# A two-layer decoder on one core: another order of turns for two samples, and other places for filler matmuls

## The diff under test

It gives four of the five engines another order of turns between the streams (SyncE's stays) and another table of fillers. No step is added, removed or altered, and each stream's own order of steps stays. The fillers number 163 at 72 steps before, and 162 at 71 steps after. On ScalarE the first stream's last step had nine steps of the second behind it and now has two; on VectorE it had 31 and now has four. The strings of three engines are cut here to their first and last lines.

```diff
@@ -36,57 +36,55 @@
 TURNS = {
     "tensor":
-        "a12 b1 a6 b1 a1 b1 a1 b1 a13 b4 a1 b5 p1 a2 b2 a2 b1 a24 b1 a3 b1 a2 b1 a2 b1 a1 b1 a1 b1 a1 b4 a1 b1 a1 b2 "
...
-        "a1 b1 a2 b2 a2 b1 a2 b1 a1 b1 a1 b1 a1 b1 a2 b1 a1 b3 a3 b3 a2 b1 a1 b2 a1 b10 a1 b1 a1 b1 a1 b2 a2 b1 a2 "
-        "b2 a5 b3 a5 b1 a1 b1 a1 b3 a1 b6 a1 b12 a1 b2 a1 b21",
+        "a12 b1 a6 b1 a1 b1 a1 b1 a13 b4 a1 b3 p1 a2 b4 a3 b1 a7 b1 a19 b1 a2 b1 a2 b1 a1 b1 a1 b2 a1 b1 a1 b2 a1 b3 "
...
+        "b10 a1 b1 a1 b1 a2 b1 a1 b1 a2 b1 a1 b1 a2 b1 a1 b1 a1 b1 a2 b1 a1 b2 a1 b1 a2 b3 a2 b2 a2 b9 a1 b3 a2 b1 "
+        "a1 b2 a1 b1 a1 b1 a1 b1 a5 b3 a3 b1 a3 b1 a1 b6 a1 b3 a1 b12 a1 b1 a1 b22",
     "vector":
-        "a6 p1 a5 p1 a17 b1 a1 b1 a3 p1 a13 b1 a1 b1 a1 b1 a1 b2 a1 b1 p1 b1 a1 p1 a2 b1 a1 b1 a2 b2 a4 b2 p3 a1 b1 "
...
-        "a3 b1 a2 b1 a1 b1 a1 b1 a2 b2 a1 b3 a1 b3 a1 b3 a4 b10 a1 b3 a1 b6 a1 b1 a1 b2 a2 b4 a2 b1 a1 b2 a1 b3 a1 "
-        "b31",
+        "a7 p1 a20 b2 a5 p2 a14 b1 a1 b2 a2 b1 p1 a1 p1 b3 a1 p1 b2 a1 b1 a1 b3 a5 p1 b1 a2 b1 p1 a1 b1 a1 b2 p1 a1 "
...
+        "a1 b2 a2 b2 a3 b2 a1 b3 a3 b1 a1 b1 a1 b2 a2 b2 a1 b1 a1 b1 a2 b1 a4 b4 a4 b1 a2 b1 a1 b1 a1 b1 a2 b3 a1 b6 "
+        "a1 b1 a4 b11 a2 b3 a1 b3 a3 b6 a1 b2 a2 b1 a1 b2 a1 b32 a1 b4",
     "scalar":
-        "a7 p1 a5 p2 a3 b1 a3 p3 a2 p1 a2 p2 a3 p3 a3 p1 a1 p1 b1 a2 b1 p1 a2 b1 a1 p1 b3 p1 b3 a2 b2 a10 b3 a6 b2 "
...
-        "a1 b1 a2 b4 a1 b13 a1 b1 a1 b3 a1 b1 a1 b10 a1 b8 a2 b2 a3 b1 a1 b2 a1 b3 a1 b2 a1 b2 a5 b1 a1 b2 a1 b1 a5 "
-        "b1 a1 b3 a8 b1 a4 b3 a4 b1 a2 b2 a2 b2 a2 b1 a1 b8 a1 b6 a5 b1 a2 b10 a1 b12 a1 b9",
+        "a7 p3 a2 p2 a6 p1 b1 a3 p2 a2 p1 a1 p2 a2 p1 a2 p1 b1 a3 p1 a3 b1 p1 a1 p2 a1 b1 a1 b1 a1 b5 a1 b2 a7 b3 a2 "
...
+        "b2 a1 b2 a1 b1 a2 b6 a1 b9 a1 b2 a1 b1 a1 b3 a1 b9 a1 b12 a4 b2 a2 b2 a1 b3 a1 b1 a5 b2 a1 b1 a2 b2 a6 b4 "
+        "a8 b1 a2 b1 a2 b2 a4 b1 a2 b2 a2 b2 a2 b1 a1 b10 a1 b1 a3 b2 a3 b2 a1 b22 a1 b7 a1 b2",
     "gpsimd":
-        "a7 b2 a2 b1 a2 b1 a1 b1 a1 b1 a1 b1 a4 b4 a1 b1 a3 b1 a1 b3 a2 b2 a3 b4 a4 b1 a4 b1 a1 b2 a1 b2 a1 b4 a2 b1 "
-        "a1 b3 a1 w1 b2 a1 b1 a4 b9 a2 b2",
+        "a7 b2 a5 b1 a1 b4 a5 b3 a1 b1 a2 b2 a2 b4 a2 b1 a2 b4 a3 b1 a4 b1 a2 b1 a1 b1 a1 b1 a1 b6 a2 b1 a1 b1 w1 b2 "
+        "a1 b1 a4 b1 a1 b9 a2 b2",
 KEEP = {
-    "self.product2 0 0": 1, "perf.score2.0 0 0": 1, "perf.score3.0 0 0": 1, "quant.turn0 0 0": 3,
-    "quant.row1 0 0": 1, "quant.hidden0 0 0": 1, "quant.hidden1 0 0": 2, "quant.hidden4 0 0": 2,
-    "quant.hidden5 0 0": 3, "quant.hidden6 0 0": 3, "quant.hidden7 0 0": 1, "quant.topT 0 0": 4,
-    "quant.row2 0 0": 4, "cross.q1 0 1": 1, "cross.turn0 0 1": 1, "cross.score2 0 1": 1, "cross.score3 0 1": 2,
-    "cross.turn2 0 1": 1, "cross.product2 0 1": 3, "sign.xT0 0 1": 3, "sign.early 0 1": 3, "perf.xT1 0 1": 1,
-    "perf.score2.1 0 1": 1, "perf.score3.1 0 1": 1, "mlstm.head6 0 1": 1, "quant.hidden5 0 1": 1,
-    "quant.hidden7 0 1": 4, "quant.taps7 0 1": 4, "quant.topT 0 1": 3, "quant.row2 0 1": 2, "self.product2 1 0": 1,
-    "cross.xT1 1 0": 1, "sign.xT0 1 0": 1, "sign.early 1 0": 1, "sign.xT1 1 0": 2, "perf.fk.0 1 0": 3,
-    "perf.state.0 1 0": 3, "perf.score0.0 1 0": 4, "perf.score3.0 1 0": 2, "perf.spread.0 1 0": 1,
-    "perf.fk.1 1 0": 4, "perf.ft.1 1 0": 4, "perf.score0.1 1 0": 3, "perf.spread.1 1 0": 4, "perf.out0 1 0": 3,
-    "mlstm.xT0 1 0": 3, "mlstm.xT1 1 0": 4, "mlstm.gate 1 0": 4, "mlstm.out2 1 0": 1, "quant.turn0 1 0": 2,
-    "quant.row1 1 0": 3, "quant.turn1 1 0": 4, "quant.hidden2 1 0": 1, "cross.xT0 1 1": 1, "perf.fq.1 1 1": 4,
-    "perf.fk.1 1 1": 4, "perf.ft.1 1 1": 3, "perf.state.1 1 1": 3, "perf.score0.1 1 1": 4, "perf.score3.1 1 1": 2,
-    "mlstm.gate 1 1": 1, "mlstm.cols 1 1": 4, "mlstm.head0 1 1": 4, "mlstm.head3 1 1": 1, "mlstm.head7 1 1": 1,
-    "mlstm.before3 1 1": 1, "mlstm.out3 1 1": 1, "quant.turn0 1 1": 3, "quant.row1 1 1": 1, "quant.hidden0 1 1": 1,
-    "quant.topT 1 1": 1, "quant.down0 1 1": 4
+    "self.product3 0 0": 1, "cross.xT0 0 0": 1, "sign.xT0 0 0": 1, "perf.score3.0 0 0": 2, "perf.fk.1 0 0": 2,
+    "quant.turn0 0 0": 2, "quant.turn1 0 0": 1, "quant.hidden1 0 0": 1, "quant.hidden2 0 0": 2,
+    "quant.hidden5 0 0": 4, "quant.hidden6 0 0": 4, "quant.topT 0 0": 4, "quant.row2 0 0": 4, "self.q 0 1": 1,
+    "cross.score0 0 1": 2, "cross.product2 0 1": 2, "cross.product3 0 1": 1, "sign.xT0 0 1": 3,
+    "sign.early 0 1": 4, "perf.score2.1 0 1": 2, "perf.score3.1 0 1": 1, "perf.spread.1 0 1": 1,
+    "mlstm.head0 0 1": 1, "quant.turn0 0 1": 1, "quant.turn1 0 1": 1, "quant.taps4 0 1": 2, "quant.hidden6 0 1": 4,
+    "quant.taps5 0 1": 1, "quant.hidden7 0 1": 4, "quant.taps6 0 1": 1, "quant.taps7 0 1": 1, "sign.xT0 1 0": 1,
+    "sign.early 1 0": 1, "perf.ft.0 1 0": 4, "perf.state.0 1 0": 3, "perf.score0.0 1 0": 2, "perf.score1.0 1 0": 2,
+    "perf.score3.0 1 0": 1, "perf.fq.1 1 0": 4, "perf.ft.1 1 0": 4, "perf.score3.1 1 0": 3, "perf.spread.1 1 0": 1,
+    "perf.out0 1 0": 4, "mlstm.xT0 1 0": 4, "mlstm.xT1 1 0": 3, "mlstm.gate 1 0": 4, "mlstm.before2 1 0": 1,
+    "mlstm.out3 1 0": 1, "quant.turn0 1 0": 1, "quant.row1 1 0": 4, "quant.turn1 1 0": 4, "sign.xT0 1 1": 1,
+    "perf.score3.0 1 1": 1, "perf.fq.1 1 1": 4, "perf.fk.1 1 1": 4, "perf.ft.1 1 1": 4, "perf.state.1 1 1": 4,
+    "perf.score0.1 1 1": 3, "perf.score1.1 1 1": 1, "perf.score3.1 1 1": 1, "mlstm.gate 1 1": 1,
+    "mlstm.cols 1 1": 2, "mlstm.head0 1 1": 4, "mlstm.head1 1 1": 4, "mlstm.head4 1 1": 2, "mlstm.out0 1 1": 3,
+    "quant.turn0 1 1": 1, "quant.turn1 1 1": 1, "quant.hidden0 1 1": 2, "quant.topT 1 1": 1, "quant.down0 1 1": 4
 }
```

## The program it belongs to

```python
x = _layernorm(x + _L0_attn_ref(x, Wk, Wq, Wv))            # causal attention            "self"
x = _layernorm(x + _L0_xattn_ref(x, ctx, ctx, mask, ...))  # masked cross attention      "cross"
x = _layernorm(x + _L0_ffn_ref(x, k0, k1, k2, s0, s1, s2)) # +-1 weights, 1024 hidden    "sign"
x = _layernorm(x + _L1_attn_ref(x, Wqkv, ..., proj))       # causal linear attention     "perf"
x = _layernorm(x + _L1_xattn_ref(x, ctx, ctx, ...))        # gated memory, 8 heads       "mlstm"
x = _layernorm(x + _L1_ffn_ref(x, w1, conv_w, conv_b, w2)) # quantized, 3 taps, silu     "quant"
```

## Baseline

| | |
|---|---|
| time, median of 3 runs (lowest, highest) | 788.8 us (787.03, 788.82) |
| the profiled execution's own time, its span | 787.03 us, 785.7 us |
| TensorE matmuls (PE) | 733.5 us busy, 93% |
| TensorE weight loads (PEld) | 479.6 us, 61% |
| VectorE (DVE) | 567.8 us, 72% |
| ScalarE (ACT) | 330.7 us, 42% |
| GpSimd (POOL) | 184.5 us, 23% |
| mean granted TensorE clock | 0.987 of full speed |

### Profiler output for the unedited kernel

The page is one execution under the profiler, slowest core; times in us unless marked ns, Lnnn a source line. Parts: engine busy times, 40 slices in busy tenths (PEclk is TensorE's granted clock), DMA queues, the critical chain, the costliest instruction groups (busy, mean ns, idle before and its releaser), DMA issues. The chain is left out here.

```text
span 785.7 us, 14795 instructions
## 1 busy us (share of the span) xinstructions
PE 733.5 (93%) x5963; PEld 479.6 (61%) x5963; DVE 567.8 (72%) x1388; ACT 330.7 (42%) x608; POOL 184.5 (23%) x277
## 2 busy tenths in 40 slices
PE   9999999999999899899989999999999998998494
PEld 5777456666648475567754576867647685646232
DVE  1657855676476879998998764848656678799786
ACT  3476322413154316475348534232343412385453
POOL 8711002420014610032522002111130712012300
PEclk9999999999999999999999999999999999999797
DMA  9503000100010000031000011000000000000001
GB/s 350 199 11 125 0 1 1 54 2 2 1 29 28 28 2 2 1 124 39 28 1 1 0 55 54 2 1 2 2 1 1 1 2 2 2 2 1 0 1 53
DMA packets 12739, 23.76 MB, mean 30 GB/s; under 512 B 768, under 2 KB 7040, under 8 KB 12416
## 3 DMA queue, kind: packets, MB, share of 16 engines
q1 hardware_dynamic: 12672, 22.82, 8.3%
HBM read 20.72 MB, written 2.10 MB: 29 GB/s over the span
## 5 line engine op out<-in xcount | busy, mean ns | idle before, releaser
L2118 POOL TENSOR_TENSOR rstd<-rstd,minus_half 128x2 f32<-128x2 f32 x56 | 42.4, 757 | 442.9 <-DVE rstd L1189 442.8
L764 PE MATMUL bank<-work,f0w 128*128 128x512 f16 x512 | 114.0, 379 | 0.1
L764 PEld LDWEIGHTS bank<-work,f0w 128*128 128x128 f16 x512 | 49.4, 98 | 59.3 <-issue 1.9
L1906 ACT ACTIVATE work<-bank 128x512 f16<-128x512 f32 x64 | 37.1, 595 | 69.4 <-PE bank L764 50.0
L1394 DVE SCALAR_TENSOR_TENSOR work<-bank,work 128x512 f16<-128x512 f32 x64 | 42.9, 686 | 26.8 <-ACT work L1906 26.5
L560 PE MATMUL bank<-bar_upper,identb 128*128 128x512 bf16 x163 | 48.1, 387 | 3.4 <-ACT work L1931 1.9
L629 PE MATMUL bank<-work 128*128 128x256 f32 x208 | 50.1, 382 | 0.0
L1476 DVE TENSOR_TENSOR work<-bank,upper 128x512 f32<-128x512 f32 x64 | 41.3, 685 | 12.0 <-PE bank L858 11.7
L1259 DVE TENSOR_REDUCE small<-bank 128x1 f32<-128x512 f32 (+3 forms) x32 | 18.8, 587 | 35.0 <-PE bank L610 35.0
L629 PEld LDWEIGHTS bank<-work 128*128 128x128 f32 x208 | 37.6, 190 | 5.7 <-issue 1.2
L858 PE MATMUL bank<-work 64*128 64x128 f32 x512 | 37.2, 284 | 2.2 <-DVE work L1476 2.1
(11 more groups left out here) (306 smaller groups left out, 1652.0 us busy)
## 6 DMA issues: line engine op xcount, KB each, us to landing
work<-in_mask SPq DMA_DIRECT2D x4, 1024.0 KB, 6.8
xT<-in_xT SPq DMA_DIRECT2D x4, 512.0 KB, 4.1
ctxT<-in_ctxT SPq DMA_DIRECT2D x4, 512.0 KB, 5.0
perf_w<-in_k SPq DMA_DIRECT2D x3, 512.0 KB, 11.7
perf_w<-in_perf_w SPq DMA_DIRECT2D x1, 1536.0 KB, 6.2
x<-in_x SPq DMA_DIRECT2D x2, 512.0 KB, 11.1
ctx<-in_w SPq DMA_DIRECT2D x2, 512.0 KB, 13.8
work<-in_w SPq DMA_DIRECT2D x1, 1024.0 KB, 16.0
```

What stands on the lines that cost most here:

```text
L764: ins = nc.tensor.matmul(u.bank[:, :], f0w1[:, k, m * P:(m + 1) * P], s.h1[part][:, k, :], start=(k == 0 and part == 0), stop=(k == NF - 1 ...
L1906: nc.scalar.activation(dst[0][:, m, :], u.bank[:, :], ACT.Relu).then_inc(s.high_made.sem, 1)
L2118: nc.gpsimd.tensor_tensor(s.rstd[:, two], s.rstd[:, two], minus_half[:, 0:2], ALU.pow).then_inc(s.rstd_made.sem, 1)
```

## Expected

TensorE was taken to bound nearly the whole kernel, so time could come only from its idle time and clock. With 1 to 3 us back in the tail, net 1.5 us below 788.8: 787.3 us, range 779 to 797.

## On the chip

The kernel now needs 0.99% more time.

The changed kernel takes 795.36 us (median of four runs, 794.0 to 796.28) against 787.97 us (787.03 to 788.82) on the same chip: a ratio of 1.0099, with an interval of 1.0081 to 1.0117. It is slower by 7.4 us. The profiled execution spans 795.2 us, 9.5 us more than the 785.7 us before, and its mean granted clock is 0.985 against 0.987.

A forecast was written before the change was run, and what follows sets the result against it.

The forecast's parts named there:

- The fillers: Filler matmuls on TensorE, 163 before and 162 after: one of about 0.38 us less, no gain worth counting.
- The tail: Last 86 us, holding 28.5 us of idle TensorE time: 1 to 3 us expected back from waits and clock.
- The long wait ahead of the down projection: TensorE waits 9.7 us for ScalarE's rounding of the first sample's hidden rows; some of it was to come back.
- The clock: Granted clock of 0.83 and 0.79 in the last two windows; a little was to come back, with two fillers placed.
- The middle: Before the last 86 us, idle pieces of one or two us: 2 or 3 us either way, VectorE itself busy.
- The strongest way to the other side: Delayed first-sample step inside the last chain, plus new TensorE waits from VectorE: together some 7 us, for 796 us.
- the delayed last step of the first stream: First sample's last step, held back until two and four second-sample steps are left; might land inside the last chain.
- VectorE's full stretches at 300 to 400 us: VectorE busy 45 to 47 us of 50 there; a step put too early stops TensorE too, giving new waits.
- the last chain: Second sample's closing steps, one after another, where ScalarE, VectorE and GpSimd alternate.

## Review

### Why the prediction was wrong in its direction

The forecast was 787.3 us, a gain of 1.5 us, with a range of 779 to 797 us. The kernel took 795.36 us against 787.97: inside the wide range, but slower by 0.99% (interval 0.81 to 1.17%).

The main cause is the new order of turns in three short stretches in the middle of the kernel: while the second stream leaves `sign` and enters `perf` in the first round, around the change of rounds, and while the second stream leaves `cross` and goes to `perf` in the second round. With the new turns everywhere but the old ones in these three stretches, the kernel took 788.41 us against 787.18 before. With the old turns everywhere but the new ones in these three, it took 799.15 us. So three stretches that make up 31% of the span before (246.5 of 785.7 us) hold nearly all of it. They grew by 3.3, 2.4 and 4.1 us in the changed kernel, 9.8 us together, against 9.5 us of the whole span.

Point by point:

- **The fillers were called not worth counting, as 162 is one less than 163.** This step failed. Their number and their length are indeed the same (48.0 us in all), but their places count: the new table alone, on the old turns, made the kernel 4.4 us slower (791.34 against 786.97 us). Of that, 1.8 us lie in one place of the tail, where two fillers more and a second spell of low clock stretched 2.39 us to 4.20. Together with the new turns it made nothing visibly worse: 795.36 us, where the new turns with the old table took 798.36 us, though the intervals of those two overlap. Whether it helps there, and by what wait, stays open.
- **The tail was to give 1 to 3 us.** Its direction held and its size was off: from the last gate of the second stream to the end the kernel went from 95.2 to 94.5 us. The long wait ahead of the down projection fell from 9.7 to 4.4 us as expected, but four waits of this kind now sum to 11.4 us where two summed to 10.2. A wait that was split was taken for one that was shortened. The clock gave nothing back: 0.89 on average in the tail before and after, although two fillers instead of one stood ahead of the second stream's first hidden projection.
- **The middle was to give 2 or 3 us either way, and went into the sum as nothing.** This is the step that failed and decided the direction. The three stretches, all in the middle, grew by 9.8 us together, and the parts between them gave back at most 0.6 us each. No reason was given for the balance beyond that a new order closes some waits and opens others, which takes the waits as independent. They are tied. In the third stretch TensorE's and ScalarE's new orders alone cost 6.5 us, and 0.7 us with VectorE's new order beside them. TensorE was also said to be busy for 46 to 50 us of every 50 up to 700 us; between 300 and 350 us it is busy for 45.05.
- **The strongest way to the other side was named as the delayed last step of the first stream plus new waits on VectorE, for 796 us.** The time came out within 1 us of that, in part by luck, as only one half of the mechanism is there. The delayed step costs nothing that can be seen, as the tail got shorter. VectorE's full stretches at 300 to 400 us hold one of the three stretches, with 2.4 us. The other two lie where VectorE is not full: 51.45 busy us of 65.5, and 56.31 of 91.5.
- **GpSimd, busy for 23% of the span, was named only for the last chain.** In the middle its new turns matter. With new turns in the three stretches only, the first took 65.9 us with GpSimd's new turns and 64.2 without, the third 91.4 and 88.2: 4.9 of the 10.8 us that the three cost in that kernel. GpSimd's four adds of a bias row (2.9 us) came to run beside VectorE instructions that TensorE waits for. VectorE's 128x136 add then took 0.71 us instead of 0.30, four tiny copies 1.32 instead of 0.38, and the norm's last step 0.90 instead of 0.41. In the changed kernel TensorE waited 1.4 us for the copies in the first stretch and 1.4 us for the norms in the third; right behind the latter the granted clock was 0.50 for 3 us, and eight projections took 4.51 us instead of 3.67. The Trainium skill ("SBUF — State Buffer", section "SBUF: two separate sides") says that VectorE needs the pair of ports that it shares with GpSimd in its 2-port modes, or when an instruction has two inputs in SBUF while GpSimd reads SBUF, and that whichever starts first holds the pair for its whole instruction. The trace agrees in the direction: the 128x136 add and the norm's last step got 0.41 and 0.49 us longer.
- **GpSimd's turns are not a cause by themselves.** With two of its steps put forward in the changed kernel, besides three of VectorE, the copies were back at 0.38 us and the first stretch 1.1 us shorter, but the time fell by only 1.1 us against the kernel with the three VectorE steps alone (793.35 and 794.49 us, intervals overlapping). And the third stretch had already got 2.6 us shorter by those VectorE steps, with GpSimd's turns as they were: one of the two waits was gone, the clock stayed at 1.00, and the projections took 3.65 us. Most of the loss there needed both orders.

In the second stretch the loss is a mismatch among engines, and no one place to mend was found. TensorE's new order alone lengthened it by 4.1 us, VectorE's alone by 10.1, the orders of VectorE, ScalarE and GpSimd without TensorE's by 7.9, and all four together by 3.2. With the first stream's scores served earlier on VectorE, ScalarE could begin 2.0 us earlier within the stretch, but its own order then stood waiting for a norm of the other stream for 4.24 us, and the stretch got 0.9 us longer. Which engine would have to be put right first there was not separated. Nor is it known what makes up the 2.0 us by which the first stretch is longer than before with all new turns but GpSimd's.

### What to carry to other kernels

Where several engines work through fixed orders and share two independent streams, an order belongs to its set: compare whole sets stretch by stretch, from one named step of the bounding engine to another, rather than by fixed windows. Look at the instructions of the least busy engine too: a GpSimd elementwise step off the critical path can stretch the VectorE instruction beside it that is on it, so look first at places where VectorE reads PSUM or works for nobody in a hurry, or put the awaited VectorE step ahead of what isn't awaited. Count fillers by where they stand, not by how many there are.

### What the runs showed of the hardware

- Beside GpSimd's 128x256 float32 instructions, most VectorE instructions with their data in SBUF were stretched, and those that read a PSUM bank were not. With the new turns in the three stretches only, the shift took 0.68 us instead of 0.16 and the norm's last step 0.90 instead of 0.41, yet the 128x512 add from a bank took 0.68 us while GpSimd was busy from 616.5 to 621.1 us, and 0.69 us without it. The Trainium skill's "SBUF — State Buffer", section "SBUF: two separate sides", calls the shared port pair "an **exclusive lock**, not a bandwidth split", taken by VectorE in a 2-port mode or with two inputs in SBUF. The add from a bank has one input in SBUF, and its unchanged 0.68 us fits that. Of two 128x136 adds in a row beside the same GpSimd adds, the first kept its 0.31 us and only the second took 0.71.
- The added time did not go with the size of VectorE's instruction. Of four copies of 128x6 in a row, two took 0.15 us and two 0.57 and 0.69, and both long ones ended within 0.03 us of the end of a GpSimd add. GpSimd is stretched too: beside VectorE's rounding, which had started first, one of its adds took 1.71 us instead of about 0.72.
- Waits too small to matter alone can be followed by a lower clock where TensorE has urgent work. After two waits of 0.58 and 0.82 us the granted clock of the window 618 to 621 us was 0.65 of full, which is a mix of the two levels, 2.4 and 1.2 GHz, and short 128x512 matmuls in it took 0.63 us instead of 0.38. With three VectorE steps put forward only a wait of 0.59 us was left there, and the clock stayed at 1.00. The same low clock costs little where TensorE is waiting anyway: in the kernel before, 730 to 740 us has a clock of 0.53 and only 3.45 busy us in 10.
